# Turning x2 and the mixing matrices in 32x32 blocks on VectorE, with DMAs carrying the blocks, in a graph layer followed by eight experts

## The chip, the cores and the metric

The kernel runs on one core of a Trainium2 chip. The time is the device time of one execution in microseconds. The engines are named as in the profile: PE is TensorE, DVE is VectorE, ACT is ScalarE, POOL is GpSimd and SP is SyncE, which issues most of the DMAs.

## What is computed

The input x holds 128 graphs of 128 nodes with 256 values each. A layer norm is followed by a gated graph layer; its result is added to x (x1). A second layer norm of x1 gives x2, which eight experts of three layers each work on; the first two have a batch norm and a relu. The weights of the experts' sum come from a softmax over the mean of x2 over all graphs.

```python
h   = layernorm(x)
msg = (A_in @ h + edge_bias) * sigmoid(h @ gate_weight + bias_gate) \
    + (A_out @ h + out_edge_bias) * sigmoid(h @ out_gate_weight + out_bias_gate) \
    + h * sigmoid(h @ loop_gate)
x1  = x + relu(msg)
x2  = layernorm(x1)
w   = softmax(mean(x2, axis=0) @ Wr + br)          # one weight per node and expert
h1  = relu(bn1(x2 @ W1[e] + b1[e])); h2 = relu(bn2(h1 @ W2[e] + b2[e]))
out = x1 + sum_e w[:, e] * (h2 @ Wo[e] + bo[e])
```

## The kernel before

Four graphs make a quad; there are 32 quads. The kernel has a first stage in slots and a second stage for the third layer. In slot s, the experts' first two layers run for quad s - 1 in eight units, one per expert, while the graph layer of quad s and the norms and gates of quad s + 1 are worked out beside them. Slots -1, 0, 1 and 30, 31, 32 are written out, slots 2 to 29 run in a loop of two. In unit u PE runs layer 1 of expert u and then layer 2 of the expert two units earlier. Each layer is split into a high and a low part of its operands (fp32r), so that one layer of one expert is 12 matmuls of 512 columns: per half of the output eight with the high part of the data and four with the low part, in two groups. Results go through PSUM banks 0 and 1 (layer 1) and 2 and 3 (layer 2); ACT's relu1 and relu2 empty them, DVE's split1 splits the result of layer 1, and SP stores the result of layer 2 to DRAM (spill) from two alternating buffers.

What a quad needs before its own slot of layer 1 is made in the slot before:

- The mixing matrix. For each graph the gates scale the adjacency matrices into one 128x128 matrix: ACT's mix_in (unit 6 of the slot before), DVE's mix_out and mix_loop behind it. PE turns the four matrices in unit 0 (mix_transposes, L968) into bank 6, ACT copies them to mixT (copy_mixT, L578), and PE's messages (L976) read mixT in unit 2. DVE then forms x1 (make_x1).
- x2. After the statistics of x1 and POOL's reciprocal root, ACT's norm2 (L539) writes x2_buf in unit 4. PE turns it in eight pieces of 128x128 in unit 6 (x_transposes, L958) into banks 7 and 6. ACT rounds these to the high part (x_hi, L519), before its relu2 of that unit, and DVE subtracts to get the low part (x_lo, L791). The first layer of the next slot waits for both. DVE's sum_x2 (L784) adds x2_buf to a running sum in unit 7.

Every engine works through its own list in the order in which the slot functions write it, unit by unit, and stops where a semaphore isn't there yet. SP's list per unit is: the spill of the unit two before, then in unit 3 the store of x1, in unit 6 the load of x for the quad after next, and last the loads of weight chunks that the table W_LOAD names. Weight chunks 0 to 15 are loaded through a ring of four and are rounded by ACT (weight_hi, L491, table W_HI) and DVE (weight_lo, L710, table W_LO) in slots -1 to 1; chunks 8 and 9 are loaded at the end of unit 7 of slot 0, and ACT rounds chunk 8 at the end of unit 0 of slot 1.

Of the kernel before, what the change touches and what calls it, by code (L numbers as in the profile page):

```python
# [5 lines left out]
ALU = mybir.AluOpType  # L6
# [5 lines left out]
P = 128  # L12
# [4 lines left out]
def adj_ffn_kernel(  # L17
# [42 lines left out]
    N_CONST, N_LATE = 9, 13  # L60
    N_WARM, N_WARM_MIX, N_WARM_X2 = 24, 20, 26
    assert N == P and D == W1.shape[2] == 2 * P and R == 512 and NQ == 32 and E == 8

# [3 lines left out]
    with ExitStack() as ctx:  # L67
# [54 lines left out]
        with ExitStack() as side_a:  # L122
            def sba(name, shape, dt=F32):
                return side_a.enter_context(nc.sbuf_tensor(name, shape, dt))

            x_ring = sba("x_ring", [P, 2, Q, D])
            h_ring = sba("h_ring", [P, 2, Q, D])
            x2_buf = sba("x2_buf", [P, Q, D])
            mix = sba("mix", [P, Q * P])
            mixT = sba("mixT", [P, Q * P])  # L130
            in_mat = sba("in_mat", [P, P])
            out_mat = sba("out_mat", [P, P])
            edge = sba("edge", [P, 2, D])
# [16 lines left out]
            xl = [sba("xl0", [P, HW], F32R), xl1]  # L150

        w_bcast = sb("w_bcast", [P, E, N])
# [38 lines left out]
        s_mix3 = sem("loop_gate_added")  # L191
        s_mixT_ps = sem("mixing_matrix_transposed")
        s_mixT = sem("mixing_matrix_ready")
        s_seed1 = sem("in_edge_bias_gated")
# [5 lines left out]
        s_acc = sem("x2_summed")  # L200
        s_xT = sem("x2_transposed")
        s_xh = sem("x2T_hi_ready")
# [66 lines left out]
        def w_at(t, layer, e, c, h):  # L269
            o = (e * KC + c) * D + h * P  # L270
            return t[:, layer, o:o + P]

        def chunk(m):

            return (m % 2, m // 2) if m < NW else (2, m - NW)
# [23 lines left out]
        def _(sp):  # L299
# [18 lines left out]
            def store_x1(s, par):  # L318
# [33 lines left out]
            def slot(s, par):  # L352
                u0 = (s - 1) * E
                for u in range(E):
                    if some(u0 + u - 2):
                        spill(u0 + u - 2, u % 2)
                    if u == 3 and some(s, NQ):
                        store_x1(s, par)
                    if u == 6 and some(s, NQ) and some(s + 2, NQ):

                        sp.wait_ge(s_x1st, s * 16 + 16)
                        sp.wait_ge(s_x2, s + 1)
                        load_x(s + 2, par)
                    for m in weights_due(W_LOAD, s, u):
                        load_w(m)
                    if u == 4 and at(s, NQ):

                        sp.wait_ge(s_x1st, NQ * 16)
                        sp.wait_ge(s_acc, NQ + 1)
                        sp.wait_ge(s_xT, NQ * KC)  # L370
# [99 lines left out]
        def _(act):  # L470
# [35 lines left out]
            def relu2(v, e):  # L506

                for c in range(KC):
# [3 lines left out]
                    relu(z2[:, e % 2, c * R:(c + 1) * R], 2 + c, 1, e, c).then_inc(s_z2, 1)  # L512

            def x_hi(t, par, c):
# [17 lines left out]
            def norm2(s, par):  # L532

                act.wait_ge(s_rs[1], s + 1)
                if some(s - 1):
                    act.wait_ge(s_acc, s + 1)
                    act.wait_ge(s_xT, s * KC)
                for q in range(Q):
# [11 lines left out]
            def mix_in(s, par):  # L550

                act.wait_ge(s_gate, s + 1)
                if some(s - 1):
                    act.wait_ge(s_mixT_ps, s)
                else:
                    act.wait_ge(s_setup, 3)
# [15 lines left out]

            def copy_mixT(s):

                act.wait_ge(s_mixT_ps, s + 1)
                if some(s - 1):
                    act.wait_ge(s_msg, s)
                nc.scalar.activation(mixT[:], bank[:, 6, :], ACT.Copy).then_inc(s_mixT, 1)  # L578
# [8 lines left out]
            def slot(s, par):  # L587
                u0 = (s - 1) * E
                for u in range(E):
# [4 lines left out]
                    if some(u0 + u):  # L594
                        relu1(u0 + u, u)
                    if u == 0 and some(s, NQ):
                        copy_mixT(s)
# [78 lines left out]
        def _(dve):  # L676
# [103 lines left out]
            def sum_x2(s):  # L780
# [4 lines left out]
                                        ALU.add).then_inc(s_acc, 1)  # L785

            def x_lo(t, par, c):

                dve.wait_ge(s_xh, t * KC + c + 1)
                cols = slice(c * R, (c + 1) * R)  # L790
                nc.vector.tensor_tensor(xl[par][:, cols], bank[:, 7 - c, :], xh[par][:, cols].bitcast(F32),  # L791
                                        ALU.subtract).then_inc(s_xl, 1)
# [11 lines left out]
            def slot(s, par):  # L804
                u0 = (s - 1) * E
                for u in range(E):
# [15 lines left out]
                    if u == 2 and some(s, NQ):  # L822
# [12 lines left out]
                    if u == 6 and some(s, NQ):  # L835
                        x_lo(s, par, 0)
                        x_lo(s, par, 1)
                    if u == 7 and some(s, NQ):
# [31 lines left out]
            def softmax(u):  # L870
# [6 lines left out]
                if u == 3:  # L877
# [6 lines left out]
                    dve.wait_ge(s_x1st, NQ * 16)  # L884
                    dve.wait_ge(s_xT, NQ * KC)
                    nc.vector.tensor_tensor(w_diag[:], ident[:, None, :].to_broadcast([P, E, N]),
# [40 lines left out]
        def _(pe):  # L927
# [24 lines left out]

            def x_transposes(t, c):

                if c == 0:
                    pe.wait_ge(s_x2, t + 1)
                for q in range(Q):
# [3 lines left out]

            def mix_transposes(s):

                pe.wait_ge(s_mix3, s + 1)
                if some(s - 1):
                    pe.wait_ge(s_xl, s * KC)
                for q in range(Q):
# [3 lines left out]
            def messages(s, par):  # L971

                pe.wait_ge(s_mixT, s + 1)
                pe.wait_ge(s_seed2, s + 1)
# [82 lines left out]
            def slot(s, par):  # L1057
                u0 = (s - 1) * E
                for u in range(E):
                    if some(u0 + u):  # L1060
                        layer1(s - 1, 1 - par, u, u0 + u)
                    if u == 0 and some(s, NQ):
# [7 lines left out]
                    if u == 6 and some(s, NQ):  # L1070
                        if at(s, 0):
                            pe.wait_ge(s_mv[1], 1)
                            keep_busy(N_WARM_X2)
                            pe.wait_ge(s_setup, 4)
                        x_transposes(s, 0)
                        x_transposes(s, 1)
                    if at(s, NQ):
# [100 lines left out]
```

## Time and profile before

| | us |
|---|---|
| median of 3 runs | 2257.95 (2257.36 to 2258.24) |
| the profiled execution | 2256.32 |
| its span, first to last instruction | 2254.4 |
| PE busy in the span | 2237.8 (99%) |
| DVE busy | 1630.8 (72%) |
| ACT busy | 1412.9 (63%) |

The slots run from the start to about 1535 us, the third layer from there to the end. A slot in the loop takes 46.65 us, from one group of messages on PE to the next. Times in the rows are counted from the first instruction. A line number is that of the kernel before; a row with x8 stands for eight instructions merged. PE's matmuls overlap, so that their starts, not their lengths, show the pace.

### The profile page before, as it was taken

To read this page: it belongs to the slowest core of one execution; us is meant where nothing else is said; L and a number is where in the kernel's file an instruction comes from. 1 tells how busy PE (TensorE), PEld (TensorE's weight loads), DVE (VectorE), ACT (ScalarE), POOL (GpSimd) and SP (SyncE) were. 2 spreads that over 40 slices of the span, in tenths; PEclk is the share of its full clock that TensorE was granted. 3 is DMA by queue.
4 is the path that set the end of the run, shared out by engine and by line. 5 is a ranking of instruction groups with operands and counts; after the bars stand their busy time and mean duration, and the time that the engine had idled before them with its cause. 6 is when DMAs were issued, how large, how long until landed. Compare 5 with 4: busy or idle time off the path is not lost.

```text
span 2254.4 us, 34832 instructions
## 1 busy us (share of the span) xinstructions
PE 2237.8 (99%) x11066; PEld 1893.8 (84%) x11066; DVE 1630.8 (72%) x2891; ACT 1412.9 (63%) x2047; POOL 127.7 (6%) x268
## 2 busy tenths in 40 slices
PE   7999999999999999999999999999999999999999
PEld 6888888888888888888888888888888888888888
DVE  7766666666666667666666666648888888889897
ACT  5767667676677767776667766665545454545454
POOL 3100001000010000000010000000000000000000
PEclk9999999999999999999999999999999999999999
DMA  4323223232233223232232322246777767777775
GB/s 131 124 106 121 112 102 121 108 115 112 106 118 117 114 104 119 112 113 112 102 121 112 119 105 112 109 170 208 233 237 230 240 230 237 234 236 237 235 236 180
DMA packets 125362, 343.11 MB, mean 152 GB/s; under 512 B 11498, under 2 KB 51602, under 8 KB 125330
## 3 DMA queue, kind: packets, MB, share of 16 engines
q1 hardware_dynamic: 123762, 341.78, 42.8%
q10 hardware_dynamic: 1568, 0.92, 0.1%
q8 instruction: 18, 0.29, 0.1%
q14 instruction: 14, 0.11, 0.0%
HBM read 174.88 MB, written 167.77 MB: 152 GB/s over the span
## 4 chain that ended last, share of the span: by engine, by line
PE 98%; issue 1%; DVE 0%; POOL 0%; DMA 0%; ACT 0%; SPq 0%; POOLq 0%
PE bank L1109 21%; PE bank L984 20%; PE bank L986 20%; PE bank L991 20%; PE bank L1117 11%; PE bank L976 2%; PE bank L958 1%; PE bank L968 1%; PE bank L938 0%; DMA x_ring<-in_x_dram 0%; DVE prod L743 0%; POOL rstd L435 0%; DVE bn L718 0%; PE bank L1130 0%; PE bank L1021 0%
## 5 line engine op out<-in xcount | busy, mean ns | idle before, releaser
L495 ACT ACTIVATE z<-bank,bn_shift,bn_scale 128x512 f32<-128x512 f32 x1024 | 785.1, 777 | 453.5 <-PE bank L991 450.6
L799 DVE CAST h1h<-z 128x1024 fp32r<-128x1024 f32 x256 | 177.4, 693 | 507.8 <-PE bank L991 505.9
L1109 PE MATMUL bank<-w_parts,h2h 128*128 128x512 f32 x2040 | 510.9, 392 | 0.0
L585 ACT ACTIVATE h2h<-z2d 128x1024 fp32r<-128x1024 f32 x256 | 271.3, 1060 | 299.5 <-PE bank L1117 251.1
L1109 PEld LDWEIGHTS bank<-w_parts,h2h 128*128 128x128 f32 x2040 | 366.9, 189 | 65.8 <-issue 0.3
L984 PE MATMUL bank<-h1h,w_parts 128*128 128x512 f32 x1024 | 410.8, 401 | 0.0
L984 PE MATMUL bank<-xh,w_parts 128*128 128x512 f32 x1024 | 398.9, 390 | 1.0 <-ACT xh L519 0.7
L986 PE MATMUL bank<-h1h,w_parts 128*128 128x512 f32 x1024 | 399.5, 390 | 0.0
L986 PE MATMUL bank<-xh,w_parts 128*128 128x512 f32 x1024 | 398.5, 389 | 0.0
L867 DVE TENSOR_TENSOR h2l<-z2d,h2h 128x1024 fp32r<-128x1024 f32 x256 | 312.8, 1222 | 85.0 <-ACT h2h L585 84.9
L801 DVE TENSOR_TENSOR h1l<-z,h1h 128x1024 fp32r<-128x1024 f32 x256 | 313.8, 1226 | 8.8
L991 PE MATMUL bank<-xl,w_parts 128*128 128x512 f32 x1024 | 315.6, 389 | 0.0
L991 PE MATMUL bank<-h1l,w_parts 128*128 128x512 f32 x1024 | 315.3, 389 | 0.0
L859 DVE TENSOR_TENSOR z2d<-z2d,w_bcast 128x1024 f32<-128x1024 f32 x256 | 311.5, 1217 | 2.2 <-DMA z2d<-z_scratch 2.0
L1117 PEld LDWEIGHTS bank<-w_parts,h2l 128*128 128x128 f32 x2040 | 278.3, 190 | 19.8
L1117 PE MATMUL bank<-w_parts,h2l 128*128 128x256 f32 x2040 | 284.5, 282 | 0.0
L984 PEld LDWEIGHTS bank<-xh,w_parts 128*128 128x128 f32 x1024 | 192.3, 188 | 41.7 <-issue 1.0
L991 PEld LDWEIGHTS bank<-h1l,w_parts 128*128 128x128 f32 x1024 | 192.2, 188 | 41.0
L991 PEld LDWEIGHTS bank<-xl,w_parts 128*128 128x128 f32 x1024 | 192.2, 188 | 39.9
L986 PEld LDWEIGHTS bank<-xh,w_parts 128*128 128x128 f32 x1024 | 192.2, 188 | 39.7
L984 PEld LDWEIGHTS bank<-h1h,w_parts 128*128 128x128 f32 x1024 | 192.5, 188 | 38.2 <-issue 0.7
L986 PEld LDWEIGHTS bank<-h1h,w_parts 128*128 128x128 f32 x1024 | 192.6, 188 | 37.8
(97 smaller groups left out, 1417.2 us busy)
## 6 DMA issues: line engine op xcount, KB each, us to landing
z_scratch<-z SPq DMA_DIRECT2D x256, 512.0 KB, 2.6
z2d<-z_scratch SPq DMA_DIRECT2D x256, 512.0 KB, 4.0
x_ring<-in_x_dram SPq DMA_DIRECT2D x32, 512.0 KB, 4.2
x_scratch<-x_ring SPq DMA_DIRECT2D x32, 512.0 KB, 3.4
x_in<-x_scratch SPq DMA_DIRECT2D x32, 512.0 KB, 4.6
out_dram<-x_out SPq DMA_DIRECT2D x31, 512.0 KB, 4.8
w_raw<-in_L_ffn_W_dram SPq DMA_DIRECT2D x16, 256.0 KB, 3.0
w_raw<-in_L_ffn_Wo_dram SPq DMA_DIRECT2D x8, 256.0 KB, 3.4
```

Of the source, the lines that this page charges most:

```text
L495: return nc.scalar.activation(z, bank[:, b, :], ACT.Relu, bias=bn_shift[:, layer, i:i + 1], scale=bn_scale[:, layer, i:i + 1])
L585: nc.scalar.activation(h2h[:, e % 2, :], z2d[:, e % ZRING, :], ACT.Copy).then_inc(s_h2h, 1)
L799: nc.vector.tensor_copy(h1h[:, par], z1[:, par]).then_inc(s_h1h, 1)
L801: nc.vector.tensor_tensor(h1l[:, par], z1[:, par], h1h[:, par].bitcast(F32), ALU.subtract).then_inc(s_h1l, 1)
L859: nc.vector.tensor_tensor(z, z, w_bcast[:, e:e + 1, :].to_broadcast([P, KC * Q, N]), ALU.mult).then_inc(s_zw, 1)
L867: nc.vector.tensor_tensor(h2l[:, e % 2, :], z2d[:, e % ZRING, :], h2h[:, e % 2, :].bitcast(F32), ALU.subtract).then_inc(s_h2l, 1)
L976: ins = nc.tensor.matmul(out_ps[:, q], mixT[:, q * P:(q + 1) * P], h_ring[:, par, q, :], start=False, stop=True, skip_group_check=True)
L984: nc.tensor.matmul(dst, w_at(w_hi, n, e, c, h), hi[:, rows], start=(c == 0), stop=False)
L986: nc.tensor.matmul(dst, w_at(w_lo, n, e, c, h), hi[:, rows], start=False, stop=False)
L991: ins = nc.tensor.matmul(dst, w_at(w_hi, n, e, c, h), lo[:, rows], start=False, stop=(c == KC - 1))
L1109: nc.tensor.matmul(bank[:, first + q, :].rearrange("p (k d) -> p k d", d=D), h2h[:, e % 2, cols], w_parts[:, :, 2, o:o + D], start=False, ...
L1117: ins = nc.tensor.matmul(bank[:, first + q, 0:D], h2l[:, e % 2, cols], w_hi[:, 2, o:o + D], start=False, stop=(e == E - 1 and c == KC - 1) ...
```

## The change

In all slots but slot 0, x2 and the mixing matrix are no longer turned by PE. DVE turns each as a grid of 32x32 blocks, which leaves every block in the 32 partitions where it was (turn_blocks in unit 4, behind split1 and ahead of the gate logits, into x2_blocks; turn_mix in unit 6, behind mix_loop, into mix_blocks). SP then issues 16 DMAs for each, one for each pair of source and target partition group (move_blocks in unit 4 behind that unit's spill, rows of 1 KB into x2T; move_mix in unit 7 behind that unit's spill and ahead of the weight loads, four pieces of 128 bytes per partition into mixT). SP waits for the turning before it issues. ACT's x_hi and DVE's x_lo read x2T from SBUF in pieces of 32 instead of PSUM; x_hi moves from before relu2 of unit 6 to behind mix_in, and x_lo from before mix_out to between mix_out and mix_loop. copy_mixT is left out. Slot 0 keeps PE's turnings, with first_x_hi and first_x_lo in the old places. The diff, cut to its core:

```diff
+            def move_blocks(s):
+
+                if some(s - 2):
+                    sp.wait_ge(s_xl, s * KC)
+                sp.wait_ge(s_xb, s)
+                for i in range(NB):
+                    for j in range(NB):
+                        sp.dma_start(x2T[j * BLK:(j + 1) * BLK, i * RUN:(i + 1) * RUN],
+                                     x2_blocks[i * BLK:(i + 1) * BLK, j * RUN:(j + 1) * RUN]).then_inc(s_xd, 16)
+
+            def move_mix(s):
+
+                sp.wait_ge(s_msg, s)
+                sp.wait_ge(s_mt, s)
+                for i in range(NB):
+                    for j in range(NB):
+                        dst = mixT[j * BLK:(j + 1) * BLK, :].rearrange("p (q m) -> p q m", m=P)
+                        src = mix_blocks[i * BLK:(i + 1) * BLK, j * P:(j + 1) * P]
+                        sp.dma_start(dst[:, :, i * BLK:(i + 1) * BLK],
+                                     src.rearrange("p (q m) -> p q m", m=BLK)).then_inc(s_md, 16)
...
+                    if u == 4 and some(s - 1) and some(s, NQ):
+                        move_blocks(s)
+                    if u == 7 and some(s) and some(s + 1, NQ):
+                        move_mix(s + 1)
                     if u == 6 and some(s, NQ) and some(s + 2, NQ):
...
             def x_hi(t, par, c):
 
-                act.wait_ge(s_xT, t * KC + c + 1)
+                act.wait_ge(s_xd, t * MOVED)
                 if some(t - 2):
                     act.wait_ge(s_l1, (t - 1) * (E * KC))
-                nc.scalar.activation(xh[par][:, c * R:(c + 1) * R], bank[:, 7 - c, :], ACT.Copy).then_inc(s_xh, 1)
+                nc.scalar.activation(by_blocks(xh[par], c), x2T_chunk(c), ACT.Copy).then_inc(s_xh, 1)
...
-                    if u == 6 and some(s, NQ):
-                        x_hi(s, par, 0)
-                        x_hi(s, par, 1)
+                    if u == 6 and at(s, 0):
+                        first_x_hi(0)
+                        first_x_hi(1)
...
                     if u == 6 and some(s + 1, NQ):
                         sigmoid(s + 1, 1 - par)
                         mix_in(s + 1, 1 - par)
+                    if u == 6 and some(s - 1) and some(s, NQ):
+                        x_hi(s, par, 0)
+                        x_hi(s, par, 1)
...
+            def turn_blocks(s):
+
+                dve.wait_ge(s_x2, s + 1)
+                if some(s - 2):
+                    dve.wait_ge(s_xd, (s - 1) * MOVED)
+                nc.vector.transpose(x2_blocks[:].rearrange("p (j k a) -> p j k a", j=NB, a=BLK),
+                                    x2_buf[:].rearrange("p q (c j a) -> p j (q c) a", c=KC,
+                                                        a=BLK)).then_inc(s_xb, 1)
...
+                    if u == 4 and some(s - 1) and some(s, NQ):
+                        turn_blocks(s)
                     if u in GATES and some(s + 1, NQ):
                         gate_logits(s + 1, 1 - par, *GATES[u])
...
                     if u == 6 and some(s + 1, NQ):
                         mix_out(s + 1, 1 - par)
+                    if u == 6 and some(s - 1) and some(s, NQ):
+                        x_lo(s, par, 0)
+                        x_lo(s, par, 1)
+                    if u == 6 and some(s + 1, NQ):
                         mix_loop(s + 1, 1 - par)
+                        if some(s):
+                            turn_mix(s + 1)
...
-                    if u == 0 and some(s, NQ):
-                        mix_transposes(s)
+                    if u == 0 and at(s, 0):
+                        mix_transposes()
```

Here BLK is 32, NB is 4, RUN is 256 elements and MOVED is 256, the count that 16 DMAs add to their semaphore. turn_mix is like turn_blocks, of mix into mix_blocks, and waits for mix_loop. messages waits for the 16 DMAs of its matrix instead of copy_mixT.

## Rows read from the trace of the kernel before

**Rows 1.** The page's chain that ended last: shares of the span by engine.
```profile
PE 98%; issue 1%; DVE 0%; POOL 0%; DMA 0%; ACT 0%; SPq 0%; POOLq 0%
```

**Rows 2.** Busy time in windows: window, length, PE, PEld, DVE, ACT, POOL, clock, DMA.
```profile
100.00:733.50 633.50, 633.50 (x2880) 526.61 (x2880) 417.61 (x988) 441.77 (x710) 49.94 (x108) 1.00 0.29 114
```

**Rows 3.** PE timeline around the x2 turnings: start us, length us, engine, line, operation.
```profile
723.99 0.62 PE L991 MATMUL bank<-xl,w_parts 128*128 128x512 f32 x2
...
726.71 0.39 PE L984 MATMUL bank<-h1h,w_parts 128*128 128x512 f32 x1
...
733.51 0.39 PE L984 MATMUL bank<-xh,w_parts 128*128 128x512 f32 x1
```

**Rows 4.** PE timeline: around the matrix's turnings; the messages of the same slot.
```profile
735.77 0.62 PE L991 MATMUL bank<-xl,w_parts 128*128 128x512 f32 x2
...
738.06 0.40 PE L984 MATMUL bank<-h1h,w_parts 128*128 128x512 f32 x1
...
747.60 1.89 PE L976 MATMUL bank<-h_ring,mixT 128*128 128x256 f32 x8
```

**Rows 5.** Groups by line and form: count | busy us, mean ns of one | idle.
```profile
L799 DVE CAST h1h<-z 128x1024 fp32r<-128x1024 f32 x256 | 177.4, 693 | 507.8 <-PE bank L991 505.9
...
L784 DVE TENSOR_TENSOR acc<-acc,x_buf 128x1024 f32<-128x1024 f32 x32 | 39.0, 1218 | 0.0
...
L958 PE MATMUL bank<-ident,x_buf 128*128 128x128 f32 x256 | 33.1, 272 | 0.0
...
L710 DVE TENSOR_TENSOR w_parts<-w_raw,w_parts 128x512 fp32r<-128x512 f32 x24 | 16.0, 686 | 0.1
```

**Rows 6.** ACT timeline of the slot: norm2, mix_in, relu2 of unit 7.
```profile
717.16 2.07 ACT L539 ACTIVATE x_buf<-x_ring,shift,rstd 128x256 f32<-128x256 f32 x4
...
729.18 1.28 ACT L558 ACTIVATE mix<-in_mat,gates 128x128 f32<-128x128 f32 x4
...
732.43 0.78 ACT L495 ACTIVATE z<-bank,bn_shift,bn_scale 128x512 f32<-128x512 f32 x1 [0.64 <-PE bank L991]
```

**Rows 7.** DVE timeline of the slot: split of unit 5, mix_out.
```profile
721.93 0.69 DVE L799 CAST h1h<-z 128x1024 fp32r<-128x1024 f32 x1 [2.27 <-PE bank L991]
...
731.34 1.13 DVE L753 SCALAR_TENSOR_TENSOR mix<-out_mat,gates,mix 128x128 f32<-128x128 f32 x4
```

**Rows 8.** SP queue timeline: two start-up constants; four weight loads in a row.
```profile
4.24 0.42 SPq L345 DMA_DIRECT2D bn_rows<-in_L_ffn_g_dram  x1
...
4.70 0.42 SPq L345 DMA_DIRECT2D bn_rows<-in_L_ffn_be_dram  x1
...
1464.12 2.60 SPq L309 DMA_DIRECT2D w_raw<-in_L_ffn_Wo_dram  x4
```

**Rows 9.** DMA queues (packets, MB, share of 16 engines); issues (count, KB, us to landing).
```profile
q1 hardware_dynamic: 123762, 341.78, 42.8%
...
q10 hardware_dynamic: 1568, 0.92, 0.1%
...
w_raw<-in_L_ffn_W_dram SPq DMA_DIRECT2D x16, 256.0 KB, 3.0
...
adj_sb<-in_adj_dram SPq DMA_DIRECT2D x1, 64.0 KB, 1.9
```

**Rows 10.** Timelines of the start: SP, ACT, PE (twice), DVE.
```profile
38.31 0.97 SPq L309 DMA_DIRECT2D w_raw<-in_L_ffn_W_dram  x2
...
42.62 0.63 ACT L491 ACTIVATE w_parts<-w_raw 128x512 fp32r<-128x512 f32 x1
...
16.58 5.69 PE L938 MATMUL bank<-ident 128*128 128x128 f32 x34 [3.24 <-ACT gates L548]
...
44.54 0.39 PE L984 MATMUL bank<-xh,w_parts 128*128 128x512 f32 x1
...
41.03 1.22 DVE L784 TENSOR_TENSOR acc<-acc,x_buf 128x1024 f32<-128x1024 f32 x1
```

**Rows 11.** Busy time in windows of the start, columns as in rows 2.
```profile
16.00:20.00 4.00, 3.42 (x20) 3.43 (x21) 3.93 (x15) 3.12 (x10) 3.19 (x1) 0.69 0.34 96
```

More of the change, by code:

```diff
@@ L61, in adj_ffn_kernel @@
     N_WARM, N_WARM_MIX, N_WARM_X2 = 24, 20, 26
+    BLK = 32
+    NB = P // BLK
+    RUN = Q * KC * BLK
+    MOVED = NB * NB * 16
     assert N == P and D == W1.shape[2] == 2 * P and R == 512 and NQ == 32 and E == 8
@@ L150, in adj_ffn_kernel @@
             xl = [sba("xl0", [P, HW], F32R), xl1]
+            x2_blocks = sba("x2_blocks", [P, HW])
+            x2T = sba("x2T", [P, HW])
+            mix_blocks = sba("mix_blocks", [P, Q * P])
         w_bcast = sb("w_bcast", [P, E, N])
@@ L191, in adj_ffn_kernel @@
         s_mix3 = sem("loop_gate_added")
-        s_mixT_ps = sem("mixing_matrix_transposed")
-        s_mixT = sem("mixing_matrix_ready")
+        s_mixT_ps = sem("first_mixing_matrix_transposed")
+        s_mixT = sem("first_mixing_matrix_ready")
+        s_mt = sem("mixing_blocks_turned")
+        s_md = sem("mixing_blocks_moved")
         s_seed1 = sem("in_edge_bias_gated")
@@ L200, in adj_ffn_kernel @@
         s_acc = sem("x2_summed")
-        s_xT = sem("x2_transposed")
+        s_xT = sem("first_x2_transposed")
+        s_xb = sem("x2_blocks_turned")
+        s_xd = sem("x2_blocks_moved")
         s_xh = sem("x2T_hi_ready")
@@ L271, in w_at, with by_blocks, x2T_chunk @@
             return t[:, layer, o:o + P]
+        def by_blocks(t, c):
+            return t[:, c * R:(c + 1) * R].rearrange("p (q i b) -> p q i b", i=NB, b=BLK)
+        def x2T_chunk(c):
+            return x2T[:].rearrange("p (i q c b) -> p c q i b", q=Q, c=KC, b=BLK)[:, c]
         def chunk(m):
@@ L369, in slot @@
                         sp.wait_ge(s_acc, NQ + 1)
-                        sp.wait_ge(s_xT, NQ * KC)
+                        sp.wait_ge(s_xl, NQ * KC)
                         sp.wait_ge(s_zst[0], NQ * 16)
@@ L512, in relu2, with first_x_hi @@
                     relu(z2[:, e % 2, c * R:(c + 1) * R], 2 + c, 1, e, c).then_inc(s_z2, 1)
+            def first_x_hi(c):
+                act.wait_ge(s_xT, c + 1)
+                nc.scalar.activation(xh[0][:, c * R:(c + 1) * R], bank[:, 7 - c, :], ACT.Copy).then_inc(s_xh, 1)
             def x_hi(t, par, c):
-                act.wait_ge(s_xT, t * KC + c + 1)
+                act.wait_ge(s_xd, t * MOVED)
                 if some(t - 2):
                     act.wait_ge(s_l1, (t - 1) * (E * KC))
-                nc.scalar.activation(xh[par][:, c * R:(c + 1) * R], bank[:, 7 - c, :], ACT.Copy).then_inc(s_xh, 1)
+                nc.scalar.activation(by_blocks(xh[par], c), x2T_chunk(c), ACT.Copy).then_inc(s_xh, 1)
             def norm1(s, par, half):
@@ L536, in norm2 @@
                     act.wait_ge(s_acc, s + 1)
-                    act.wait_ge(s_xT, s * KC)
+                    act.wait_ge(s_xT, KC)
+                if some(s - 2):
+                    act.wait_ge(s_xb, s - 1)
                 for q in range(Q):
@@ L552, in mix_in @@
                 act.wait_ge(s_gate, s + 1)
-                if some(s - 1):
-                    act.wait_ge(s_mixT_ps, s)
+                if some(s - 2):
+                    act.wait_ge(s_mt, s - 1)
+                elif some(s - 1):
+                    act.wait_ge(s_mixT_ps, 1)
                 else:
@@ L571, in seed_in, with copy_mixT @@
                 ins.then_inc(s_seed1, 1)
[L573 to L577, printed above, removed]
+            def copy_mixT():
+                act.wait_ge(s_mixT_ps, 1)
                 nc.scalar.activation(mixT[:], bank[:, 6, :], ACT.Copy).then_inc(s_mixT, 1)
@@ L595, in slot @@
                         relu1(u0 + u, u)
[L596 to L600 removed]
+                    if u == 0 and at(s, 0):
+                        copy_mixT()
+                    if u == 6 and at(s, 0):
+                        first_x_hi(0)
+                        first_x_hi(1)
                     if u == 3 and at(s, NQ):
@@ L785, in sum_x2, with turn_mix, first_x_lo @@
                                         ALU.add).then_inc(s_acc, 1)
+            def turn_blocks(s):
+                dve.wait_ge(s_x2, s + 1)
+                if some(s - 2):
+                    dve.wait_ge(s_xd, (s - 1) * MOVED)
+                nc.vector.transpose(x2_blocks[:].rearrange("p (j k a) -> p j k a", j=NB, a=BLK),
+                                    x2_buf[:].rearrange("p q (c j a) -> p j (q c) a", c=KC,
+                                                        a=BLK)).then_inc(s_xb, 1)
+            def turn_mix(s):
+                dve.wait_ge(s_mix3, s + 1)
+                if some(s - 2):
+                    dve.wait_ge(s_md, (s - 1) * MOVED)
+                nc.vector.transpose(mix_blocks[:].rearrange("p (j q a) -> p j q a", j=NB, a=BLK),
+                                    mix[:].rearrange("p (q j a) -> p j q a", j=NB, a=BLK)).then_inc(s_mt, 1)
+            def first_x_lo(c):
+                dve.wait_ge(s_xh, c + 1)
+                cols = slice(c * R, (c + 1) * R)
+                nc.vector.tensor_tensor(xl[0][:, cols], bank[:, 7 - c, :], xh[0][:, cols].bitcast(F32),
+                                        ALU.subtract).then_inc(s_xl, 1)
             def x_lo(t, par, c):
                 dve.wait_ge(s_xh, t * KC + c + 1)
-                cols = slice(c * R, (c + 1) * R)
-                nc.vector.tensor_tensor(xl[par][:, cols], bank[:, 7 - c, :], xh[par][:, cols].bitcast(F32),
+                nc.vector.tensor_tensor(by_blocks(xl[par], c), x2T_chunk(c), by_blocks(xh[par], c).bitcast(F32),
                                         ALU.subtract).then_inc(s_xl, 1)
@@ L834, in slot @@
                         bn_second()
-                    if u == 6 and some(s, NQ):
-                        x_lo(s, par, 0)
-                        x_lo(s, par, 1)
+                    if u == 6 and at(s, 0):
+                        first_x_lo(0)
+                        first_x_lo(1)
                     if u == 7 and some(s, NQ):
@@ L884, in softmax @@
                     dve.wait_ge(s_x1st, NQ * 16)
-                    dve.wait_ge(s_xT, NQ * KC)
+                    dve.wait_ge(s_xl, NQ * KC)
                     nc.vector.tensor_tensor(w_diag[:], ident[:, None, :].to_broadcast([P, E, N]),
@@ L951, in bn_transposes, with x_transposes @@
                 ins.then_inc(s_bnT, 1)
-            def x_transposes(t, c):
+            def x_transposes(c):
                 if c == 0:
-                    pe.wait_ge(s_x2, t + 1)
+                    pe.wait_ge(s_x2, 1)
                 for q in range(Q):
@@ L960, in x_transposes, with mix_transposes @@
                 ins.then_inc(s_xT, 1)
[L962 to L966, printed above, removed]
+            def mix_transposes():
+                pe.wait_ge(s_mix3, 1)
                 for q in range(Q):
@@ L971, in messages @@
             def messages(s, par):
-                pe.wait_ge(s_mixT, s + 1)
+                if some(s - 1):
+                    pe.wait_ge(s_md, s * MOVED)
+                else:
+                    pe.wait_ge(s_mixT, 1)
                 pe.wait_ge(s_seed2, s + 1)
@@ L1061, in slot @@
                         layer1(s - 1, 1 - par, u, u0 + u)
-                    if u == 0 and some(s, NQ):
-                        mix_transposes(s)
+                    if u == 0 and at(s, 0):
+                        mix_transposes()
                     if u == 2 and some(s, NQ):
@@ L1069, in slot @@
                         keep_busy(N_WARM_MIX)
[L1070 to L1076, printed above, removed]
+                    if u == 6 and at(s, 0):
+                        pe.wait_ge(s_mv[1], 1)
+                        keep_busy(N_WARM_X2)
+                        pe.wait_ge(s_setup, 4)
+                        x_transposes(0)
+                        x_transposes(1)
                     if at(s, NQ):
```

## The prediction

> **What bounds the kernel now.** I read the chain of waits first: 98% of the span is TensorE, and no other engine's share reaches 1% [rows 1]. The split by stage comes next: from 100 to 733.5 us, inside the stage that the change touches, PE is busy for the whole stretch at full granted clock, DVE for 66% of it and ACT for 70% [rows 2]. So a step that leaves PE shortens the stage by what it took there, as long as the work in its place on DVE, the SP queue and ACT comes in time. The prediction is therefore two sums: what PE loses, and how much air each new arrival has before its deadline.
>
> **What leaves PE.** In unit 6 of each slot PE turns x2 (8 instructions), in unit 0 the mixing matrix (4). Their price is read from PE's timeline as the time by which the matmuls behind them come late, not from an instruction's length, since lengths overlap. Undisturbed layer matmuls start (733.51 - 726.71) / 30 = 0.2267 us apart. For x2: after the two matmuls that start at 723.99 the next would start at 724.44, and the one six further on at 725.80; the trace has that one at 726.71 [rows 3]: 0.905 us per slot. For the matrix: 735.77 + 8 x 0.2267 = 737.58, and the trace has 738.06 [rows 4]: 0.48 us. The 256 instructions of the first kind are 32 slots of 8 [rows 5]; slot 0 keeps both turnings, and slot 1's matrix belongs to the start-up below. So 31 x 0.905 + 30 x 0.48 = 28.1 + 14.4 = 42.5 us leave PE.
>
> **What DVE gets.** A turning of x2 (128x1024) in unit 4 and one of the matrix (128x512) in unit 6. The trace has no such instruction. Lower bound: the 128x1024 cast, 0.693 us; upper bound: two passes like the sum over x2, 2 x 1.218 = 2.44 us [rows 5]. I take one such pass, 1.22 us, the nearest row in that it moves the same fp32 elements from SBUF to SBUF, and 0.65 us for the matrix, half the size. By the Trainium skill (VectorE: DVE Perf Modes, section The three transpose paths) a 128x128 turning of 2-byte data takes 311 ns on VectorE; eight of them would be 2.5 us, an estimate from that page which no run here shows, and the deadline below would still just be met by it. x_lo now reads SBUF in pieces of 32; the same operation from SBUF took 0.686 us (the weights' remainder [rows 5]), which I use.
>
> **The x2 path, with the clock running.** I follow the slot whose unit 4 is at 716 us. ACT's norm2 runs from 717.16 for 2.07 us, to 719.23 [rows 6]. DVE has its split behind it by then and stands before the turning, with unit 4's gate logits queued behind it. Turning from 719.25 to 720.5, logits to 721.8; the next split starts at 721.93 in the trace, after 2.27 us of idle time [rows 7], so nothing is late there. SP issues 16 DMAs from 720.6. The start-up constants are issued 0.46 us apart (4.24, 4.70) [rows 8]; so the last one starts at 720.6 + 15 x 0.46 = 727.5. From issue to landing the 64 KB adjacency load took 1.9 us [rows 9]; these have 32 KB each: landed at 729.4. From unit 6 on everything is 0.9 earlier than in the trace, as PE no longer turns x2. ACT ends mix_in at 729.18 + 1.28 - 0.9 = 729.5 [rows 6] and finds x_hi's data there; two pieces of about 0.6, as ACT takes for 128x512 from SBUF [rows 10], end at 730.7, and relu1 of unit 7 (0.78) has its first half done at 731.5. Deadline: PE starts the next slot's first matmul, 733.51 in the trace [rows 3], at 732.6, and needs x_hi and the bank that relu1 frees; the low part is due four matmuls later, at 733.5. x_lo, behind mix_out on DVE (1.13 [rows 7]), is there at about 732.0. The least air is relu1's, 1.1 to 1.4 us. So the path is hidden. The matrix's turning ends at about 733.8, the split of unit 7 starts some 1 us late, and its reader, layer 2 two units later, is over 5 us away.
>
> **What is queued behind on SP.** The store that falls due in unit 5 waits behind the 16 issues until 727.9. Its buffer is wanted by relu2 of unit 7 at 732.43 - 0.9 = 731.5 [rows 6]; even with 3.0 us to land it is there at 730.9. The matrix: SP issues from 733.8 to 741.2, landed at 742.7; PE wants it in unit 2 of the next slot, at 747.60 - 1.4 = 746.2 [rows 4]: 3.5 us of air, and the stores behind it come 2 us late with over 6 us to spare. Its 2048 pieces of 128 bytes are 128 per DMA engine. The small constants' queue spent 0.1% (rounded: 0.05 to 0.15) of 16 x 2254.4 us on 1568 packets [rows 9], 12 to 35 ns each; 128 x 35 = 4.5 us is less than the 7.4 us of issue, so issue decides. In the steady slots I cost all new work at nothing, under PE's own matmuls; the price if that cover goes is rival (a).
>
> **The start, where the cover is missing.** In slot 0 the move of slot 1's matrix stands on SP ahead of the loads of weight chunks 8 and 9, which the trace has from 38.31 on. In the changed order they wait for it: mix_loop ends where the sum over x2 starts, 41.03; turned at 41.7; 16 issues of 0.46 end at 49.1. The load lands 2.8 to 3.0 us later, about 51.9 [rows 9]. ACT, in order, rounds chunk 8 ahead of relu1 of unit 1, at 42.62 in the trace [rows 10]; now it stands until 51.9, rounds (0.63), frees the bank at 53.3, and PE starts unit 2, at 44.54 in the trace, at 53.3: 8.8 us late. PE then has stood for some 9 us, and its clock may fall: after a pause of 3.24 us before 16.58 [rows 10] it was granted 0.69 on average over 16 to 20 [rows 11], that is 2.5 us at the half level and 1.2 us lost. I add 1.2, bounds 0 and 3. The start: 10.0 us, between 7 (issues 0.37 apart) and 13.
>
> **Sum.** 42.5 - 10.0 = 32.5 us. The profiled execution's own time is 2256.3 (span 2254.4), so 2223.8; it lies 1.6 below the median of the runs, 2257.95, from which 2225.4. I forecast 2225.
>
> **Rivals.** (a) Issues come slower. Four weight loads issued back to back took 2.60 us, 0.65 apart [rows 8]. The x2 path has air until a landing at about 730.8, up to 0.55 us an issue; beyond that every 0.1 us costs 1.5 us in each of 31 slots, 46 us. At 0.65 the slots lose 1.45 x 31 = 45 us and the start 3 more: 2273, slower than before; at 0.62 nothing is gained. For it: that row. Against it: the run of constants at 0.46, and that nothing else is issued beside the moves. Slower than before by this: 15%; a part of the gain lost: 10%.
> (b) The start is covered after all (ACT's relu1 or the load comes earlier than I see): 2215, down to 2213. Nothing in the rows speaks for it; 8%.
> (c) A small piece costs as much as the mean packet of the big queue: 42.8% of 16 x 2254.4 us over 123762 packets, 125 ns [rows 9]. Then 128 x 125 = 16 us, landed at 751.7, 5.5 us late in each of 30 slots: 2390. Against it the small constants' 12 to 35 ns; 3%.
> (d) The moves don't overlap: each of the 16 waits for the landing of the one before, 1.9 us [rows 9]; 30 us a set instead of 9, some 20 us late in each slot, near 2850. The Trainium skill (DMA: Bandwidth & Descriptors, section Anatomy of one DMA) gives each DMA a fixed part of about 2 us, and its rules ask to coalesce small ones; this trace's constants, issued 0.46 apart, don't bear out that it is paid in series. 2%.
>
> **How the numbers follow.** The forecast, hidden in the slots with a paid start: 62%, 2216 to 2236 by the bounds of start and issue. Faster by over 0.2%: the forecast, (b) and 8 of the 10% in which (a) takes a part: 0.78. Within 0.2% (4.5 us, about what a measurement of this kernel tells from no change): 0.04. Slower: 0.18, the rest of (a), (c) and (d). The range leaves out (c), (d) and the far half of (a): 2212 to 2258.
>
> **What would show it.** Right: no turnings on PE but slot 0's; a slot 1.4 us shorter, without PE waits at its first matmul; issues about 0.46 apart and the last x2 block landed about 9 us after the first issue; a PE wait of about 9 us near 44 us, ended by ACT's relu1 behind a weight load, and half clock behind it. Wrong: PE waiting for x_hi or relu1 in each slot, a DVE turning over 2.4 us, or issues over 0.55 us apart.

## The result and the profile after

The changed kernel takes 2304.16 us (median of 4 runs, 2303.61 to 2305.47), the kernel before beside it 2258.09 (2257.36 to 2258.32): a ratio of 1.0205 [1.0193, 1.0217], 46 us slower. The forecast was 2225, faster. The profiled execution took 2303.76 us, with a span of 2301.6.

The chain that ended last, shares of the span by engine; [rows 1] are its counterpart.

```profile
PE 57%; SPq 24%; ACT 7%; DMA 5%; issue 4%; DVE 2%; ACTq 0%; POOL 0%; DVEq 0%; POOLq 0%
```

And the window of [rows 2] in the kernel after, columns as there:

```profile
100.00:733.50 633.50, 611.10 (x2663) 498.64 (x2663) 432.98 (x982) 420.55 (x673) 49.50 (x108) 1.00 0.36 126
```

PE carried 98% of the chain and now carries 57%; a quarter of it is SP issuing DMAs. In the window PE stands for 633.5 - 611.1 = 22.4 us, where before it stood for none, and its granted clock is 1.00 on average in both. Who is waited for is in the list of waits (us in total, times, longest):

```profile
ACT xh L566 <- DMA x2T<-x_blocks: 79.7, 31, 3.8
DVE xl L866 <- ACT xh L566: 62.1, 30, 3.2
...
PE bank L1068 <- ACT z L537: 41.4, 33, 2.0
...
PE bank L1060 <- DMA mixT<-mix_blocks: 12.9, 29, 2.1
```

Read from the top, this is one path: 31 times, once per quad, ACT's x_hi (L566) waits for the moved x2, DVE's x_lo (L866) for x_hi, and PE's first matmul of the next slot (L1068) for relu1, which stands behind x_hi on ACT. The messages (L1060) wait for the moved matrix besides.

Where the 47.2 us of span went, from the starts of the messages and of the third layer on PE:

| stretch | before | after | difference |
|---|---|---|---|
| messages of slot 0 to those of slot 1 | 23.2 | 38.6 | +15.4 |
| slot 1 to 2 | 47.19 | 50.09 | +2.9 |
| slot 2 to 3 | 46.65 | 49.13 | +2.5 |
| the 28 slots behind | 1306.3 | 1328.1 | +21.8 (0.78 each) |
| messages of slot 31 to the third layer | 87.70 | 92.19 | +4.5 |
| third layer | 719.3 | 719.3 | 0 |

**One slot.** The timelines around the turn of a slot at 715 us (the slot of [rows 3 to 7] runs some 17 us earlier here). SP's queue:

```profile
703.47 10.08 SPq L348 DMA_DIRECT2D x2T<-x_blocks  x16
713.84 0.95 SPq L332 DMA_DIRECT2D z_scratch<-z  x2
...
719.39 10.33 SPq L359 DMA_DIRECT2D mixT<-mix_blocks  x16
```

DVE:

```profile
702.14 1.25 DVE L844 STREAM_TRANSPOSE x_blocks<-x_buf 128x1024 f32<-128x1024 f32 x1 [0.92 <-ACT x_buf L588]
...
715.60 1.29 DVE L866 TENSOR_TENSOR xl<-x2T,xh 128x512 fp32r<-128x512 f32 x2 [2.08 <-ACT xh L566]
...
718.08 0.71 DVE L853 STREAM_TRANSPOSE mix_blocks<-mix 128x512 f32<-128x512 f32 x1
```

ACT:

```profile
711.06 1.28 ACT L609 ACTIVATE mix<-in_mat,gates 128x128 f32<-128x128 f32 x4
714.94 1.15 ACT L566 ACTIVATE xh<-x2T 128x512 fp32r<-128x512 f32 x2 [2.60 <-DMA x2T<-x_blocks]
716.00 2.77 ACT L537 ACTIVATE z<-bank,bn_shift,bn_scale 128x512 f32<-128x512 f32 x4
```

PE:

```profile
714.94 0.61 PE L1075 MATMUL bank<-h1l,w_parts 128*128 128x512 f32 x2
716.81 0.50 PE L1068 MATMUL bank<-xh,w_parts 128*128 128x512 f32 x1 [1.26 <-ACT z L537]
...
719.68 0.39 PE L1068 MATMUL bank<-h1h,w_parts 128*128 128x512 f32 x1
...
730.11 0.61 PE L1075 MATMUL bank<-xl,w_parts 128*128 128x512 f32 x2
731.08 1.99 PE L1060 MATMUL bank<-h_ring,mixT 128*128 128x256 f32 x8 [0.36 <-DMA mixT<-mix_blocks]
```

DVE has x2 turned at 703.39 and SP begins at once. Its 16 issues take 10.08 us, 0.63 each, so the last starts at about 712.9, and the data is there 2 us later, at 714.94. ACT was free at 712.34 and stood for 2.60 us; relu1, behind x_hi, starts at 716.00. At the undisturbed pace of 0.2267 us, PE's matmul at 716.81 would have started at 714.94 + 2 x 0.2267 = 715.39: 1.42 us late. The 12 matmuls up to 719.68 lose 2.87 - 2.72 = 0.15 more. The messages at 731.08 would have started at 730.56: 0.52. Together 2.1 us per slot come back, where 1.39 had been taken out.

**The start.** SP, with ACT and PE below it:

```profile
43.63 10.41 SPq L359 DMA_DIRECT2D mixT<-mix_blocks  x16
54.09 8.37 SPq L326 DMA_DIRECT2D w_raw<-in_L_ffn_W_dram  x6
```

```profile
57.14 0.63 ACT L533 ACTIVATE w_parts<-w_raw 128x512 fp32r<-128x512 f32 x1 [13.20 <-DMA w_raw<-in_L_ffn_W_dram]
```

```profile
29.29 7.70 PE L1021 MATMUL bank<-ident 128*128 128x128 f32 x52 [3.17 <-DVE mv L781]
...
58.58 0.77 PE L1068 MATMUL bank<-xh,w_parts 128*128 128x512 f32 x1 [12.20 <-DVE w_parts L762]
```

The windows of the start, columns as in [rows 2]:

```profile
52.00:56.00 4.00, 0.00 (x0) 0.00 (x0) 0.00 (x0) 0.00 (x0) 0.00 (x0) 0.50 0.27 40
56.00:60.00 4.00, 1.42 (x4) 1.16 (x4) 1.42 (x3) 2.86 (x5) 0.00 (x0) 0.50 0.76 255
60.00:64.00 4.00, 4.00 (x16) 3.32 (x15) 2.66 (x7) 1.70 (x3) 2.22 (x4) 0.82 0.34 104
```

The load of weight chunk 8, which stood at 38.31 before [rows 10], is issued at 54.09, behind the 16 matrix moves. ACT waits for it for 13.20 us, and PE stands for 12.20 with its clock going to the half level.

**The two slots behind it.** In slot 1 to 2 PE stands twice within 4 us, and then its clock falls (PE, then the windows with columns as in [rows 2]):

```profile
96.07 0.50 PE L1068 MATMUL bank<-xh,w_parts 128*128 128x512 f32 x1 [1.48 <-ACT z L537]
98.38 0.75 PE L1075 MATMUL bank<-xl,w_parts 128*128 128x512 f32 x2 [1.12 <-DVE xl L866]
```

```profile
98.00:100.00 2.00, 1.62 (x5) 1.34 (x6) 1.97 (x6) 2.00 (x6) 0.00 (x0) 0.74 0.68 266
100.00:102.00 2.00, 2.00 (x6) 1.52 (x6) 1.97 (x4) 0.55 (x2) 0.00 (x0) 0.50 0.15 45
102.00:104.00 2.00, 2.00 (x10) 1.60 (x9) 1.09 (x1) 0.93 (x2) 0.00 (x0) 0.91 0.16 25
```

In this slot ACT rounds a weight chunk between the late x_hi and relu1, and DVE rounds the low part of that chunk ahead of mix_out and x_lo. The two waits cost 1.48 + 1.12 us, and the clock some 1.7 more (0.26, 0.50 and 0.09 of 2 us each). Together that is 4.3: the 2.9 of the table and the 1.39 that had left PE. In slot 2 to 3 the clock doesn't fall; there PE stands for 1.27 us at its first matmul and for 2.15 at the messages.

**The end of the slots.** SP in slot 31, and ACT:

```profile
1509.83 10.05 SPq L348 DMA_DIRECT2D x2T<-x_blocks  x16
1519.93 2.12 SPq L326 DMA_DIRECT2D w_raw<-in_L_ffn_Wo_dram  x4
1522.09 11.76 SPq L332 DMA_DIRECT2D z_scratch<-z  x4
```

```profile
1527.18 2.79 ACT L537 ACTIVATE z<-bank,bn_shift,bn_scale 128x512 f32<-128x512 f32 x4 [3.54 <-DMA z_scratch<-z]
```

Four loads for the third layer stand between the moves and the next spill. The spill leaves SP at 1522.09 only, and ACT's relu2 waits 3.54 us for its buffer. PE stands for 1.11 us at the slot's first matmul and for 1.98 behind that relu2, and its clock falls once more (0.54 from 1529 to 1531 us, 0.61 to 1533), which takes some 1.7 us.

### The profile page after: what moved, and what is told of

It is laid out like the page before. It is cut to its first block, busy times and chain, and to the rows that moved or that the text cites. A ratio compares the mean times of both kernels' runs of the same rounds, so it can differ in the third digit from the quotient of the medians.

```text
span 2301.6 us, 35172 instructions
## 1 busy us (share of the span) xinstructions
PE 2218.6 (96%) x10694; PEld 1855.5 (81%) x10694; DVE 1690.6 (73%) x2953; ACT 1393.5 (61%) x2016; POOL 126.1 (5%) x268
## 4 chain that ended last, share of the span: by engine, by line
PE 57%; SPq 24%; ACT 7%; DMA 5%; issue 4%; DVE 2%; ACTq 0%; POOL 0%; DVEq 0%; POOLq 0%
PE bank L1192 20%; SPq L359 12%; SPq L348 11%; PE bank L1200 11%; PE bank L1075 7%; PE bank L1068 7%; PE bank L1070 7%; ACT z L537 3%; PE bank L1060 3%; ACT x_buf L588 2%; DMA x2T<-x_blocks 2%; DMA mixT<-mix_blocks 2%; DVE x_blocks L844 2%; ACT xh L566 1%; PE bank L1021 1%
## 5 line engine op out<-in xcount | busy, mean ns | idle before, releaser
L537 ACT ACTIVATE z<-bank,bn_shift,bn_scale 128x512 f32<-128x512 f32 x1024 | 776.0, 778 | 427.8 <-PE bank L1075 421.6
L1068 PE MATMUL bank<-xh,w_parts 128*128 128x512 f32 x1024 | 403.7, 394 | 52.3 <-ACT z L537 39.4
L1068 PE MATMUL bank<-h1h,w_parts 128*128 128x512 f32 x1024 | 405.5, 396 | 2.0 <-ACT z L537 2.0
L1068 PEld LDWEIGHTS bank<-xh,w_parts 128*128 128x128 f32 x1024 | 192.7, 188 | 105.7 <-ACT z L537 45.9
L1068 PEld LDWEIGHTS bank<-h1h,w_parts 128*128 128x128 f32 x1024 | 192.8, 188 | 42.9 <-issue 3.0
```

The lines of the kernel that those rows point to most:

```text
L537: return nc.scalar.activation(z, bank[:, b, :], ACT.Relu, bias=bn_shift[:, layer, i:i + 1], scale=bn_scale[:, layer, i:i + 1])
L1068: nc.tensor.matmul(dst, w_at(w_hi, n, e, c, h), hi[:, rows], start=(c == 0), stop=False)
```

## The experiments

Two theories. A: SP's issues set it; a move with both ends in SBUF takes longer to issue than the constants that the forecast took its price from, and 16 in a row bring x2 and the matrix too late. B: it is the new order on ACT and DVE (x_hi behind mix_in, x_lo behind mix_out, turnings ahead of the logits), which would hold PE up however fast the moves were. The diffs below are cut to their core.

**Half of the moves** (e2_half_moves). All else stays; the blocks that are not carried are zeroed once at the start.

```diff
-                    for j in range(NB):
+                    for j in range(NB // 2):
                         sp.dma_start(x2T[j * BLK:(j + 1) * BLK, i * RUN:(i + 1) * RUN],
...
-                    for j in range(NB):
+                    for j in range(NB // 2):
                         dst = mixT[j * BLK:(j + 1) * BLK, :].rearrange("p (q m) -> p q m", m=P)
```

> The changed kernel with 8 of the 16 moves in each set; the other half of the turned blocks is never carried and stays zero. Everything else (DVE turnings, order on ACT and DVE, sizes of the moves) is as in the change. Theory A (issue cost): a set takes 5.1 us less, more than the 2.6 us for which ACT stands before x_hi, so no engine waits for a move; the slot falls to about 45.3 us and the start loses 7 to 9 us instead of 15: about 2225. Theory B (the order on ACT and DVE, or the added DVE work, makes PE late): the slot stays at 47 us or more, 2290 to 2300.

Measured: 2223.80 us (2223.53 to 2225.58), ratio to before 0.9848 [0.9831, 0.9864]. The same window as above:

```profile
100.00:733.50 633.50, 633.50 (x2801) 525.69 (x2800) 454.23 (x1036) 446.62 (x714) 51.69 (x112) 1.00 0.41 145
```

PE stands for nothing again, a slot is 45.26 us, 46.65 - 45.26 = 1.39 shorter than before. The order on ACT and DVE is that of the changed kernel, so B falls. Half of the moves are also half of the bytes; e7 below carries all of them. The interval from slot 0 to slot 1 is 32.1 us instead of 38.6: its eight matrix moves take 5.26 us on SP instead of 10.41, 5.15 less; the rest of these 6.5 us is about the 1.6 us by which the clock differs at the start (last section).

**What an issue costs** (e5_issue_a, e6_issue_b). The kernel before, with 16 idle DMAs of one kind at the places of the two move sets; eight kinds in two kernels.

```diff
+                    if u in (4, 7) and some(s - 1) and some(s, NQ):
+                        dummy(s, par, u)
...
+                        if kind == "sbuf to sbuf, 32 rows":
+                            dst, src = spare[rows, u // 7, cols], gate_w[i * 32:i * 32 + 32, 0, :]
+                        elif kind == "dram to sbuf, 32 rows":
+                            dst, src = spare[rows, u // 7, cols], x[j, i * 32:i * 32 + 32, :]
```

> The kernel before, with 16 more DMAs from SP in units 4 and 7 of each slot into a spare tile that nobody reads, of four kinds, so that the cost of an issue is read by itself: even slots, unit 4, SBUF to SBUF, 32 rows of 1 KB (as the change's); odd slots, unit 4, DRAM to SBUF, 32 rows of 1 KB; even slots, unit 7, SBUF to SBUF, 16 rows of 1 KB; odd slots, unit 7, SBUF to SBUF, 128 rows of 256 bytes. If the source's place sets the cost, DRAM to SBUF is at about 0.46 apart and the others at 0.63. If the number of rows does, 16 rows are faster than 32 and 128 slower. If neither, all are at 0.63 and the start-up constants were fast because of where they stood. The time stays near 2258, since PE does not wait for these.

> As the other issue measurement, four further kinds: even slots, unit 4, SBUF to SBUF, 32 rows of 1 KB to the same partitions; odd slots, unit 4, SBUF to DRAM, 32 rows of 1 KB; even slots, unit 7, DRAM to SBUF, 128 rows of 256 bytes; odd slots, unit 7, SBUF to SBUF, 8 rows of 1 KB. If both ends in SBUF make an issue slow, SBUF to DRAM is at about 0.48 like DRAM to SBUF, and the two SBUF to SBUF kinds at 0.63 whatever their rows; if an SBUF source alone does it, SBUF to DRAM is at 0.63 too.

SP's queue in the first: DRAM to SBUF 32 rows; SBUF to SBUF 128 rows of 256 bytes, 32 rows, 16 rows.

```profile
719.92 7.65 SPq L352 DMA_DIRECT2D spare<-in_x_dram  x16
737.13 10.23 SPq L352 DMA_DIRECT2D spare<-gate_w  x16
766.57 10.08 SPq L352 DMA_DIRECT2D spare<-gate_w  x16
783.79 10.02 SPq L352 DMA_DIRECT2D spare<-gate_w  x16
```

And in the second: SBUF to DRAM 32 rows; SBUF to SBUF 8 rows; SBUF to SBUF within the same partitions; DRAM to SBUF 128 rows of 256 bytes.

```profile
719.28 7.64 SPq L352 DMA_DIRECT2D spare_scratch<-gate_w  x16
736.49 10.76 SPq L352 DMA_DIRECT2D spare<-gate_w  x16
765.93 10.06 SPq L352 DMA_DIRECT2D spare<-gate_w  x16
783.16 7.88 SPq L352 DMA_DIRECT2D spare<-in_x_dram  x16
```

With one end in DRAM, 16 issues take 7.64 to 7.88 us, 0.48 to 0.49 each (the second issue takes longer, and those behind it start 0.46 to 0.47 us apart, as the constants did); with both in SBUF 10.02 to 10.76, 0.63 to 0.67 each. Rows (8 to 128), bytes and whether partitions are crossed hardly matter. The times, 2258.29 and 2257.72 us (one run each), and the slot of 46.65 us are those of before: the issues alone cost PE nothing while nobody waits for what they carry.

**The first matrix by PE** (e1_first_matrix_pe). Slot 1's matrix stays with PE, ACT and DVE as in the kernel before; the moves begin with slot 2's.

```diff
-                    if u == 7 and some(s) and some(s + 1, NQ):
+                    if u == 7 and some(s - 1) and some(s + 1, NQ):
                         move_mix(s + 1)
...
-                    if u == 0 and at(s, 0):
-                        mix_transposes()
+                    if u == 0 and at(s, 0, 1):
+                        mix_transposes(s)
```

> The changed kernel, but slot 1's matrix is still turned by PE, so nothing stands ahead of weight chunks 8 and 9 on SP. Theory A (the loss is SP's issue cost, 0.63 us for each of the 16 moves, paid once at the start by the weight loads and in each slot by the x2 set): only the start's share goes, the wait of PE of 12.2 us and the half clock behind it; about 15 us off, up to 20, so 2284 to 2289, and the slot stays at 47.4 us. Theory B (the start loses for another reason, for example because x2 of slot 1 is late): under 5 us off.

Measured: 2293.20 us (2288.16 to 2295.20), ratio 1.0146 [1.0130, 1.0163]. The interval from slot 0 to slot 1 fell from 38.6 to 24.85 us, as A has it. The total fell by 11 us, not by the 13.75, and lies above the 2284 to 2289 that were expected. In the profiled execution the third slot behind the start takes 49.08 instead of 47.54 (PE had just stood for 2.27 us, and its granted clock is 0.50 from 150 to 152 us) and the end 93.21 instead of 92.19. A slot in the loop stays at 47.4. So the start's loss and the slots' are separate: taking away the one leaves the other.

**x2 alone, the matrix alone** (e3_x2_only, e4_matrix_only). In the one the matrix is turned by PE in all slots, in the other x2 is, in the places of the kernel before; e4 also turns slot 1's matrix by PE.

```diff
-                    if u == 7 and some(s) and some(s + 1, NQ):
-                        move_mix(s + 1)
...
-                        if some(s):
-                            turn_mix(s + 1)
```

```diff
-                    if u == 4 and some(s - 1) and some(s, NQ):
-                        move_blocks(s)
...
-                act.wait_ge(s_xd, t * MOVED)
+                act.wait_ge(s_xT, t * KC + c + 1)
```

> The x2 half of the change alone: x2 by DVE and 16 moves as in the change, the matrix turned by PE and copied by ACT in all slots as before. Theory A (issue cost): the x2 set still comes about 2.5 us after ACT is ready for it, so the slot pays a wait of 1.3 to 1.8 us at its first matmul, and 0.48 us for PE's turning of the matrix: 45.26 + 0.48 + 1.5 = 47.2 us; the start is as in the kernel before. About 2272 to 2282. If instead the matrix's moves were what makes the slot long, the slot would be 45.75 us and the time about 2232.

> The matrix half alone, from slot 2 on (slot 1's by PE): x2 turned by PE in all slots, x_hi and x_lo in their old places. Theory A: 16 moves at 0.63 and 1.8 us to land, from the turning's end, come about 1 us before PE wants the matrix; the slot is 46.65 - 0.48 = 46.17 us: 2242 to 2246. If a set of 16 moves on SP hurts in any place (through the stores behind it, or SBUF traffic), the slot is longer than 46.2 us.

x2 alone: 2285.70 us (2282.57 to 2286.79), ratio 1.0114 [1.0096, 1.0133]. The slot is 47.25 us where 47.2 was expected, but the total is above the range: slot 1 to 2 takes 51.07 (3.9 more than before), the end 4.7 more, and the first interval 2.7 more. The last is the clock at the start, where 52 filler matmuls take 8.79 us instead of 6.07 (last section); in slot 1 to 2 the clock falls too, to 0.50 from 88 to 90 us. The waits are those of the changed kernel, without the matrix's:

```profile
ACT xh L564 <- DMA x2T<-x_blocks: 79.8, 31, 3.7
...
PE bank L1063 <- ACT z L535: 40.7, 33, 2.7
```

The matrix alone: 2243.84 us (2242.83 to 2244.29), ratio 0.9932 [0.9914, 0.9950], within what was expected; the slot is 46.15, PE waits for the moved matrix in one slot of 30, for 0.4 us (a weight load), and the end is 87.70 as before. So the matrix's half gives its 0.5 us per slot, and x2's half costs 0.6 instead of giving 0.9. The loss at the end is also x2's.

**x2 through DRAM** (e7_through_dram). If an issue costs what it costs, there should be fewer. The turned blocks go to DRAM in one store, and four loads of 32 partitions each gather them; the matrix keeps its 16 moves, and slot 1's is turned by PE as in e1.

```diff
-                for i in range(NB):
-                    for j in range(NB):
-                        sp.dma_start(x2T[j * BLK:(j + 1) * BLK, i * RUN:(i + 1) * RUN],
-                                     x2_blocks[i * BLK:(i + 1) * BLK, j * RUN:(j + 1) * RUN]).then_inc(s_xd, 16)
+                sp.dma_start(x2_dram, x2_blocks[:]).then_inc(s_xs, 16)
+                sp.wait_ge(s_xs, s * 16)
+                for j in range(NB):
+                    sp.dma_start(x2T[j * BLK:(j + 1) * BLK, :].rearrange("p (i r) -> p i r", i=NB),
+                                 x2_dram[:, j * RUN:(j + 1) * RUN].rearrange("(i p) r -> p i r",
+                                                                             i=NB)).then_inc(s_xd, 16)
```

> The first experiment's start (slot 1's matrix by PE), and x2's blocks go through DRAM: one store of 512 KB from x2_blocks, a wait for its landing, and four loads of 32 partitions x four rows of 1 KB into x2T, five issues instead of 16. The matrix keeps its 16 moves. Theory A: store 0.4 and 2.7 to land, four issues of at most 0.63, 3 to land: x2T is there about 8.5 us after the turning instead of 12, ahead of ACT; the slot is 45.3 us, the start costs little: 2216 to 2222, faster than both. Theory B (order on ACT and DVE): no gain over the first experiment.

Measured: 2217.51 us (2217.22 to 2217.81), ratio to before 0.9817 [0.9800, 0.9833]: faster than both kernels. SP's queue and the landing times of the two hops (the list of DMA issues):

```profile
705.42 0.33 SPq L348 DMA_DIRECT2D x_blocks_scratch<-x_blocks  x1
708.05 1.75 SPq L351 DMA_DIRECT2D x2T<-x_blocks_scratch  x4
...
718.93 10.29 SPq L363 DMA_DIRECT2D mixT<-mix_blocks  x16
```

```profile
x_blocks_scratch<-x_blocks SPq DMA_DIRECT2D x31, 512.0 KB, 2.6
x2T<-x_blocks_scratch SPq DMA_DIRECT2D x124, 128.0 KB, 2.9
```

The last of the four loads is issued at about 709.4 and lands 2.9 us later, at 712.3: 6.9 us behind the first issue at 705.42, where the 16 moves took 714.94 - 703.47 = 11.5. ACT's x_hi follows mix_in at 714.20 without a wait. The slot is 45.26 us. The slots behind the start gain most: slot 1 to 2 takes 47.33 and 2 to 3 takes 45.39, where the changed kernel took 50.09 and 49.13, and the clock doesn't fall there. Some 1.5 us are still lost in the first of them, where PE stands for 0.30 us for relu1, 0.48 for x_lo and 0.58 for the matrix. The end, 86.80, has no loss.

## Why the prediction was wrong

**The step that failed** is the price of an issue: "The start-up constants are issued 0.46 us apart (4.24, 4.70); so the last one starts at 720.6 + 15 x 0.46 = 727.5". The constants come from DRAM; the moves have both ends in SBUF, and those take 0.63 us. The set lands 15 x (0.633 - 0.46) = 2.6 us later than forecast, which is ACT's wait of 2.60 us, while the path had 1.1 to 1.4 us of air (time to spare) by the prediction's own count. What is left is PE's 1.42 us at the first matmul. The prediction's own sum with 0.63 in the place of 0.46 would have come out slower than before.

**The whole difference.** The forecast's span was 2254.4 - 32.5 = 2221.9 us; the measured one is 79.7 longer. The 28 steady slots carry 60.6 of that, 2.16 each, of which x2 makes 1.57 and the matrix 0.52. The start carries 5.4, the two slots behind it 8.2 and the end 5.4.

**Rival (a)** was this mechanism, with its break-even at 0.55 us and its size: at 0.63 it gives (0.63 - 0.55) x 15 = 1.2 us per slot, and the slots show 1.4 to 1.6. It had 25% in all, 15% for slower. What held its chance down was choosing the two constants of [rows 8] over the four weight loads beside them, at 0.65 a piece. Those loads were near the mark by chance: they too come from DRAM, and their 0.65 is a mean over a first issue of 1.03 us and three others that start 0.51 to 0.55 us apart; in the kernel after four of them take 2.12 us (0.53). The rival's own time, 2273, is 31 us short: it had no term for the matrix, for the two slots behind the start and for the end. The row that would have priced this, a DMA from SBUF to SBUF, was not in the trace of before, so the range of the price should have reached from 0.46 to 0.65 with no side taken, and the sign of the answer with it.

**What leaves PE**: right. 1.39 us per slot in e2 and e7, against 0.905 + 0.48 = 1.385.

**DVE's part**: right. The turnings take 1.25 and 0.71 us (1.22 and 0.65 taken); the estimate from the figure of the Trainium skill (VectorE: DVE Perf Modes, section The three transpose paths) had come to 2.5, and this trace shows half of that for eight 128x128 pieces of fp32. x_hi takes 1.15 for two and x_lo 1.29 for two, as forecast.

**The matrix**: hidden on its own, not behind x2. Its 3.5 us of air lost 2.9 to the issues (10.33 instead of 7.4 us), and 2.7 more because x_lo stands ahead of mix_loop on DVE and itself waits for x2, which moved SP's first issue from a forecast 716.7 in this trace's time to 719.39. PE's own delay of 1.57 gives some back: 2.9 + 2.7 - 3.5 - 1.57 = 0.5, and 0.52 is measured. In e4, without x2's delay, one wait of 0.4 us is left in 30 slots.

**The start**: the mechanism nearly as foreseen (PE's wait was ended by DVE's low part of chunk 8, at 58.49; relu1, which the prediction named, was done at about the same time), the size not: 15.4 us instead of 10.0 (the bound was 13). 3.0 us are the issues, 10.41 instead of 7.4. 1.6 us are PE's 52 filler matmuls of the start, which took 7.70 us here and 6.07 in the profile before, so that x2's first turning and all behind it came later; e1 and e7 have the 7.70 as well and a first interval of 24.85 and 24.84, e2 and e4 have 6.07. At the half clock the first six matmuls took 2.70 us instead of 1.36, so 1.3 lost where 1.2 was put down. Of the 0.7 that are left, 0.3 are a later start of the moves (43.63 us, where 41.7 and the 1.6 come to 43.3) and some 0.25 the load's landing (3.05 us instead of 2.8). The two slots behind, which lost 2.9 and 2.5, were not in the sum at all: the moves are late there too, and in the first of them the weight work behind x_hi and the fall of the clock add to it.

**The end**: missed altogether. The paragraph on what is queued behind on SP took one steady slot, with one spill behind the moves. In slot 31 four weight loads stand there too, and 4.5 us went, PE's usual stall for x2 and some 1.7 us of clock included.

**Rivals (b) to (d)**: the start was not covered. Pieces of 128 bytes are cheap, and a matrix move lands 1.8 us after its issue like one of x2. The moves do overlap: 16 are issued in 10.08 us and the last is there some 2 us later. What is paid in series is the issue. The Trainium skill (DMA: Bandwidth & Descriptors, section Anatomy of one DMA) names a fixed part of about 2 us per DMA, measured for DMAs that GpSimd issues. The moves here are issued by SP and land 1.8 us after their issue, and this part is seen once a set, not 16 times.

## What to carry to other kernels

Price a DMA's issue by a row with the same kinds of ends; where there is none, put the whole spread into the range, above all if the break-even lies inside it. Try few large moves in the place of many small ones, even with a detour through DRAM: here five DMAs carried x2 4.6 us sooner than 16, on a path with about 1 us of air. And follow the issuing queue through the first and the last slot as well as a steady one; what stands behind the new issues differs there, and there the new waits also brought PE's clock down.

## What had not been expected of the hardware

In sets of 16 DMAs an issue on SP's queue takes 0.63 to 0.67 us when both ends are in SBUF and 0.48 to 0.49 when one is in DRAM, for 8 to 128 rows alike (with DRAM 32 and 128) and even within the same partitions. Why is open. A store to DRAM and four loads back, 2.6 and 2.9 us to landing, are there after 6.9 us, 16 direct moves after 11.5.

PE's clock at the start was not the same from profile to profile. In the profile before, the fillers (matmuls that only keep PE busy) run at full clock:

```profile
29.22 6.07 PE L938 MATMUL bank<-ident 128*128 128x128 f32 x52 [3.17 <-DVE mv L729]
```

The kernel after has the same 52 behind the same pause of 3.17 us (its row stands above, at 29.29), and they take 7.70 us: from 28 to 32 and from 32 to 36 us the granted clock is 0.84 and 0.74 on average, between the levels of 1.2 and 2.4 GHz, where before it is 1.00. Both run the same instructions in that stretch. So do e5_issue_a and e6_issue_b, which differ from slot 1 on only, and they too differ here:

```profile
29.62 7.70 PE L972 MATMUL bank<-ident 128*128 128x128 f32 x52 [3.17 <-DVE mv L763]
30.57 6.07 PE L972 MATMUL bank<-ident 128*128 128x128 f32 x52 [3.17 <-DVE mv L763]
```

Their first intervals are 24.81 and 23.19 us. So some 1.6 us of a kernel's start, in e3 2.7, can come and go with the clock alone.
